# Transposed patches of a depthwise convolution stored channel by channel instead of position by position, and the attention weights prepared ahead of the depthwise stage

## The chip, the cores and the metric

The kernel runs on the 8 cores of one Trainium2 chip. Each core works on its own 2 of the 16 images and has all the weights; the cores do not talk to each other. The metric is the device time of the slowest core in microseconds (us), as the median of several executions.

## What is computed

The input x is 16 images of 64 channels and 56 x 56 pixels. Two blocks follow each other, each behind a group normalisation (32 groups, so pairs of channels) and each added to its own input:

```python
def conv_block(x, ...):                 # x is normalised by groups
    rep = silu(bn(conv3x3(x, w3)) + bn(conv1x1(x, w1)))
    y = rep + conv7x7(x, dw7, groups=64) + conv7x7(x, dwk, groups=64)
    return silu(bn(y))

def attention_block(x, ...):            # linear attention, 8 heads of 8
    q, k, v = xs @ Wq, xs @ Wk, xs @ Wv
    Q, K = elu(q) + 1, elu(k) + 1
    KV = einsum('bshd,bshv->bhdv', K, v / L)
    Z = 1 / (einsum('blhd,bhd->blh', Q, K.sum(1)) + 1e-6)
    msg = layer_norm(einsum(Q, KV, Z) * L @ Wm)
    h1 = relu(concat([xs, msg]) @ W1)
    return xs + layer_norm(h1 @ W2)

x = x + conv_block(_gn(x), ...)
x = x + attention_block(_gn(x), ...)
```

The part that this change is about is the sum of the two depthwise 7 x 7 convolutions, which the kernel computes as one.

## The kernel before

Five engines run programs of their own, written out by hand, and meet at semaphores. What an engine does next is the order of the code, and a wait holds back everything behind it on that engine. The partitions hold 2 images x 64 channels, the free dimension the pixels.

**The depthwise convolution on TensorE.** The image is cut into bands of 8 rows and blocks of 8 x 8 outputs. A window of 8 rows x 14 columns around a block has 112 values for each image and channel. Transposes on TensorE (`transpose(g)`, 14 groups of 4 windows) bring them into a PSUM bank with the 112 window values on the partitions and 4 windows x 2 images x 64 channels along the free dimension. ScalarE rounds each group to fp16 into `t_hi` (`high(g)`), and VectorE puts the rest, the bank minus `t_hi`, in fp16 into `t_lo` (`low(g)`). `windows(tile, g)` names the place of a group in them: 8 positions (window x image, `q`) of 64 channels (`c`). `depthwise(k)` then does, for each of 8 channels of a bank, 6 matmuls: two bands (`s`), each with `t_hi` times the upper half of the taps, `t_hi` times their lower half and `t_lo` times the upper half. The weights that TensorE loads are 128 positions of one channel in `t_hi` or `t_lo`; what streams past them are the 64 columns of a table of taps, `bands`, read with a step of two fp16 values in 8 runs of 8. Each matmul has a weight load of its own. There are 64 channels, so 384 pairs of load and matmul, in 8 banks (`NBK`), of which 4 are in use at a time.

**Around it.** The 3 x 3 convolution is `convolve(t)`, 36 matmuls of 448 columns for each band of 8 rows, the two images side by side in the array. Bands 0 and 1 run before the depthwise stage (`CONV_AT`), 2 to 6 behind it. VectorE copies each depthwise bank out (`evacuate(k)`), the sync engine (SP) writes every two banks to DRAM (`y_dram`) and reads them back in image order into `yb` (`back(g)`, two loads for each of four groups). The loads of a group are issued behind the store of the next. VectorE then waits for all of `yb`, adds it to `rep` (`add_depthwise(t)`), ScalarE applies the second SiLU (`leave(t)`), and GpSimd or VectorE adds it to x. The second normalisation and the attention follow.

**The weights of the attention** are prepared on VectorE between the copies of the depthwise banks: the centred `wm_bd` and `w2c`, the scales `inv`, `sig_qk` and `sig_qkv`, `h_bias`, and the fp16 halves of the projections (`cut_halves`). They are used only in the attention, from about 120 us on.

A bank of the transposes becomes free for group g when `low(g - 4)` is done, and the depthwise stage starts when all `high` and `low` are.

Of the kernel before, what the change touches and what calls it, by code (L numbers as in the profile page):

```python
# [5 lines left out]
F32 = mybir.dt.float32  # L6
F16 = mybir.dt.float16
ALU = mybir.AluOpType
ACT = mybir.ActivationFunctionType
# [78 lines left out]
def conv_and_linear_attention(nc, x, taps, conv_in, att_in, out):  # L88
# [6 lines left out]
    with ctx:  # L95
# [63 lines left out]
        win_f = sb("win_f", [P, HB, PC, ROWS])  # L159
        t_hi = sb("t_hi", [KIN, TCOLS, C], F16)  # L160
        t_lo = sb("t_lo", [KIN, TCOLS, C], F16)
        y_all = sb("y_all", [P, C * BLK * BLK])
# [111 lines left out]
        def windows(tile, g):  # L274
            return tile[:, g * TGRP * IMGS:(g + 1) * TGRP * IMGS, :].rearrange("p q c -> p (q c)")

# [79 lines left out]
        def _(pool):  # L356
# [45 lines left out]
            for tile in (t_hi, t_lo):  # L402
                tail = tile[:, HB * STRIP:, :].rearrange("p q c -> p (q c)")
                nc.gpsimd.memset(tail.bitcast(F32), 0.0).then_inc(zeroed, 1)

# [74 lines left out]
        def _(act):  # L480
# [50 lines left out]
            def high(g):  # L531

                act.wait_ge(tr_ps, g + 1)
                nc.scalar.activation(windows(t_hi, g), bank[g % 4][0:KIN, :], ACT.Copy).then_inc(thi_done, 1)  # L534

# [7 lines left out]
            for t in range(HB):  # L543
                if t < NCH:
                    pad(t)
                if t == min(CONV_AT):
                    nc.scalar.preload_act_table(ACT.Silu)
                if t == 2:

                    act.wait_ge(w3_scaled, 1)  # L550
                    nc.scalar.activation(conv_w[:, 0, :, :], w3f, ACT.Copy).then_inc(w3_high, 1)
                for g in GROUPS_AT[t]:
                    high(g)
                if t in REP_AT:
                    convolved(REP_AT[t])
            convolved(2)
            convolved(3)
# [147 lines left out]
        def _(dve):  # L705
# [91 lines left out]
            def low(g):  # L797

                dve.wait_ge(thi_done, g + 1)
                nc.vector.tensor_tensor(windows(t_lo, g), bank[g % 4][0:KIN, :], windows(t_hi, g), ALU.subtract).then_inc(tlo_done, 1)  # L800

# [22 lines left out]
            for t in range(2, NCH):  # L824
# [5 lines left out]
                if t == 4:  # L830
                    biases()
            for t in range(NCH - 2, HB):
                for g in GROUPS_AT[t]:
                    low(g)

            def evacuate(k):

                dve.wait_ge(dw_ps, k + 1)
                nc.vector.tensor_copy(y_sb[:, k * BKC:(k + 1) * BKC, :].rearrange("p c f -> p (c f)"), bank[k % 4][0:NQ, :]).then_inc(yev_done, 1)  # L839

            dve.wait_ge(zeroed, 2)
            evacuate(0)

            step(nc.vector.reduce_sum(tmp[:, 5:6], wmf[:, :], AX.X))
# [5 lines left out]
            step(nc.vector.tensor_scalar(w2c[:, :], w2f[:, :], tmp[:, 6:7], None, ALU.add))  # L850
            evacuate(1)
            step(nc.vector.tensor_scalar(sig[:, 0:2], sig[:, 0:2], 1.0, None, ALU.max))
# [3 lines left out]
            step(nc.vector.tensor_tensor(sig_qk[:, :], sig[:, 0:1], sig[:, 1:2], ALU.mult))  # L856
            step(nc.vector.tensor_tensor(sig_qkv[:, :], sig_qk[:, :], sig[:, 2:3], ALU.mult))
            for k in range(3):
                step(nc.vector.tensor_scalar(qkv_f[:, k, :], qkv_f[:, k, :], inv[:, k:k + 1], None, ALU.mult))
            evacuate(2)  # L860
            for w in (w1f0, w1f1):
                step(nc.vector.tensor_scalar(w[:, :], w[:, :], inv[:, 3:4], None, ALU.mult))
            evacuate(3)
            for s, h in enumerate(halves):
                n = slice(s * C, (s + 1) * C)
                cut_halves(wq_w[h, 0, n], wq_w[h, 1, n], qkv_f[h, 0, :])
                evacuate(4 + s)
            kv_raw = qkv_f[:, 1:3, :].rearrange("p k n -> p (k n)")
# [3 lines left out]
            dve.sem_inc(weights, 1)  # L872
            for k in range(6, NBK):
                evacuate(k)

# [163 lines left out]
        def _(pe):  # L1039
# [64 lines left out]
            def depthwise(k):  # L1104
# [3 lines left out]
                for c in range(k * BKC, (k + 1) * BKC):  # L1108
                    if c % GRP == 0:
                        pe.wait_ge(band_in[c // GRP], 16 * ROWS)  # L1110
                    dst = bank[k % 4][:, (c % BKC) * BLK * BLK:(c % BKC + 1) * BLK * BLK].rearrange("p (c r) -> p c r", c=BLK)
                    for s in range(2):
                        windows = [tile[:, s * STRIP:s * STRIP + M, c] for tile in (t_hi, t_lo)]
                        taps = [bands[:, c, s * ROWS:s * ROWS + BLK * PITCH, half].rearrange("p (c r) -> p c r", r=PITCH)[:, :, 0:BLK]
                                for half in range(2)]
                        nc.tensor.matmul(dst, windows[0], taps[0], start=(s == 0), stop=False)  # L1116
                        nc.tensor.matmul(dst, windows[0], taps[1], start=False, stop=False)  # L1117
                        mm = nc.tensor.matmul(dst, windows[1], taps[0], start=False, stop=(s == 1))  # L1118
# [217 lines left out]
```

## Time and profile before

| | before |
|---|---|
| median of 3 runs | 195.45 us (193.99 to 197.13) |
| profiled execution, slowest core (core 7), span | 195.3 us |
| spans of the 8 cores in it | 187.3 to 195.3 us |
| busy: TensorE matmuls, weight loads, VectorE, ScalarE, GpSimd | 78%, 53%, 64%, 46%, 37% |
| depthwise stage on TensorE | from 52.4 to 87.1 us |

Busy shares are of the whole span. Matmuls are pipelined and their recorded ends are modelled, so a TensorE that is busy is not one at its peak: what a matmul costs is read from the distance between two starts, not from its length. Times inside the profile are counted from the first instruction of the core. The profiled execution is told by its span; 195.3 us is 0.15 us below the median of the runs.

### The profile page before, as it was taken

What the parts mean: (1) busy time and instruction counts of PE and PEld (TensorE: products, weight loads), DVE (VectorE), ACT (ScalarE), POOL (GpSimd) and SP (SyncE); (2) the same over time, 40 slices, a digit from 0 to 9 for tenths busy, and PEclk for the clock granted to TensorE, in tenths of its full rate; (3) what the DMA queues carried; (4) which work ended last, traced back from release to release, by engine and by line L of the source; (5) the groups of instructions that cost most, each with busy time, mean ns of one, the idle gap of its engine ahead of it and who ended that gap; (6) DMA issues with size and microseconds to landing.
All of it is one profiled execution on the core that took longest, in us unless ns stands there. A gap on an engine that the chain in (4) does not pass through costs nothing.

```text
span 195.3 us, 3335 instructions; the slowest of 8 cores (187.3 to 195.3 us)
## 1 busy us (share of the span) xinstructions
PE 152.4 (78%) x1251; PEld 102.8 (53%) x1251; DVE 124.5 (64%) x250; ACT 90.7 (46%) x171; POOL 71.7 (37%) x96
## 2 busy tenths in 40 slices
PE   1912883099999999999999749868779399979951
PEld 0802862056699999994555646535433044323320
DVE  0599999962525322420037755999769975999973
ACT  2131586205600000000359757988278338868762
POOL 8900399970500000000008604960256556624210
PEclk9995569559995555555999997999999759999999
DMA  5846999980001138558900000000000000011121
GB/s 118 250 158 115 156 163 147 175 156 5 16 0 32 54 78 90 125 43 147 98 7 0 0 0 3 0 3 2 0 3 0 0 0 0 20 42 57 54 95 66
DMA packets 17615, 12.09 MB, mean 62 GB/s; under 512 B 7288, under 2 KB 16056, under 8 KB 17600
## 3 DMA queue, kind: packets, MB, share of 16 engines
q1 hardware_dynamic: 17312, 11.06, 31.4%
q10 hardware_dynamic: 288, 0.83, 1.6%
q8 instruction: 10, 0.16, 0.4%
q14 instruction: 5, 0.04, 0.1%
HBM read 7.76 MB, written 3.30 MB: 57 GB/s over the span
## 4 chain that ended last, share of the span: by engine, by line
PE 46%; DVE 20%; SPq 9%; DMA 8%; issue 7%; ACT 7%; POOL 1%; DVEq 0%; ACTq 0%
PE bank L1099 12%; SPq L316 7%; PE bank L1116 6%; PE bank L1117 6%; PE bank L1118 6%; DMA pad<-moving 4%; DMA taps_raw<-taps 3%; PE bank L1246 3%; PE bank L1057 3%; DVE xs_lo L989 2%; DVE rep L880 2%; DVE y_all L921 2%; PE bank L1222 2%; PE bank L1255 2%; DMA table<-tab 2%
## 5 line engine op out<-in xcount | busy, mean ns | idle before, releaser
L1116 PE MATMUL bank<-arena,t_hi 112*128 112x64 f16 x128 | 34.5, 275 | 0.0
L1117 PE MATMUL bank<-arena,t_hi 112*128 112x64 f16 x128 | 34.5, 275 | 0.0
L1118 PE MATMUL bank<-arena,t_lo 112*128 112x64 f16 x128 | 34.4, 274 | 0.0
L1099 PE MATMUL bank<-pad,conv_w 128*64 128x448 f16 x252 | 29.9, 405 | 4.8 <-DMA pad<-moving 4.8
L539 ACT ACTIVATE rep<-bank,conv_b,conv_s 128x448 f32<-128x448 f32 x7 | 8.5, 1214 | 46.0 <-PE bank L1099 46.0
L1116 PEld LDWEIGHTS bank<-arena,t_hi 112*128 112x128 f16 x128 | 28.3, 221 | 0.4 <-issue 0.4
L1117 PEld LDWEIGHTS bank<-arena,t_hi 112*128 112x128 f16 x128 | 28.3, 221 | 0.0
L1118 PEld LDWEIGHTS bank<-arena,t_lo 112*128 112x128 f16 x128 | 28.3, 221 | 0.0
L1099 PEld LDWEIGHTS bank<-pad,conv_w 128*64 128x64 f16 x252 | 16.1, 125 | 17.7 <-issue 10.2
L1057 PE MATMUL bank<-ones 128*128 128x256 f16 x122 | 18.6, 318 | 4.9 <-POOL pair_off L381 4.3
L839 DVE COPY y_all<-bank 98x512 f32<-98x512 f32 x8 | 5.5, 692 | 23.9 <-PE bank L1118 23.9
L1057 PEld LDWEIGHTS bank<-ones 128*128 128x128 f16 x122 | 13.6, 115 | 8.4 <-POOL pair_off L381 4.3
L457 POOL TENSOR_TENSOR y_all<-y_all,arena 128x512 f32<-128x512 f32 (+3 forms) x8 | 8.2, 1024 | 21.8 <-ACT arena L611 21.8
L534 ACT ACTIVATE t_hi<-bank 112x512 f16<-112x512 f32 x14 | 7.8, 598 | 13.4 <-PE bank L1083 13.4
L880 DVE SCALAR_TENSOR_TENSOR rep<-yb,dw_scale,rep 128x448 f32<-128x448 f32 x7 | 5.9, 865 | 12.1 <-DMA yb<-y_dram 11.4
L433 POOL MEMSET arena<- 128x8 f32 x6 | 0.3, 108 | 35.9 <-PE bank L1118 35.9
L463 POOL TENSOR_TENSOR win_f<-arena,win_f 64x512 f16<-64x512 f32 (+3 forms) x8 | 8.6, 1078 | 12.8 <-DVE win_f L978 12.8
L438 POOL TENSOR_TENSOR xbuf<-xbuf,yb 128x448 f32<-128x448 f32 x6 | 7.4, 1238 | 16.0 <-ACT yb L561 15.9
L800 DVE TENSOR_TENSOR t_lo<-bank,t_hi 112x512 f16<-112x512 f32 x14 | 9.0, 685 | 6.2 <-ACT t_hi L534 5.9
L1083 PE MATMUL bank<-ident,win_f 128*112 128x128 f32 x56 | 9.5, 328 | 4.4 <-DVE win_f L790 4.2
L424 POOL TENSOR_TENSOR moving<-win_f,pad 64x448 f16<-64x448 f32 x7 | 10.1, 1436 | 7.1 <-ACT pad L528 5.7
L1246 PE MATMUL bank<-win_f,w2c 128*64 128x512 f32 (+3 forms) x16 | 7.2, 534 | 5.6 <-DVE win_f L996 3.3
(206 smaller groups left out, 358.5 us busy)
## 6 DMA issues: line engine op xcount, KB each, us to landing
arena<-table SPq DMA_DIRECT2D x16, 224.0 KB
y_dram<-y_all SPq DMA_DIRECT2D x4, 392.0 KB
yb<-y_dram SPq DMA_DIRECT2D x8, 196.0 KB, 6.1
xbuf<-x SPq DMA_DIRECT2D x3, 448.0 KB, 10.0
out<-xbuf SPq DMA_DIRECT2D x4, 256.0 KB, 2.0
pad<-moving SPq DMA_DIRECT2D x14, 58.0 KB, 6.5
conv_raw<-conv_in ACTq DMA_DIRECT2D x1, 456.0 KB, 6.5
att_raw<-att_in ACTq DMA_DIRECT2D x1, 352.0 KB, 9.1
```

What stands on the lines that cost most here:

```text
L316: sp.dma_start(dst, src).then_inc(band_in[g], 16)
L424: nc.gpsimd.tensor_tensor(by_halves(inside(low[h], t)), in_bands(t, h), by_halves(inside(high[h], t)), ALU.subtract).then_inc(pad_done, 1)
L463: nc.gpsimd.tensor_tensor(x1_lo[n % 2][h, 0:w], mn[n % 2][h, 0:w], x1_hi[n % 2][h, 0:w], ALU.subtract).then_inc(ml1_done, 1)
L800: nc.vector.tensor_tensor(windows(t_lo, g), bank[g % 4][0:KIN, :], windows(t_hi, g), ALU.subtract).then_inc(tlo_done, 1)
L880: nc.vector.scalar_tensor_tensor(rv, yb[:, cols(t)], dw_scale[:, 0:1], rv, ALU.mult, ALU.add).then_inc(y_done, 1)
L1057: nc.tensor.matmul(bank[5][:, 0:2 * P], idle[:, 0:P], idle, start=True, stop=True)
L1083: mm = nc.tensor.transpose(bank[g % 4][0:KIN, k * P:(k + 1) * P], window(g * TGRP + k), ident[:, :])
L1099: mm = nc.tensor.matmul(bank[6 + t % 2][h, 0:CH], conv_w[:, half, 3 * a + b, :], pads[img][:, t * ROWS + a:(t + 1) * ROWS + a, b:b + W], s ...
L1116: nc.tensor.matmul(dst, windows[0], taps[0], start=(s == 0), stop=False)
L1117: nc.tensor.matmul(dst, windows[0], taps[1], start=False, stop=False)
L1118: mm = nc.tensor.matmul(dst, windows[1], taps[0], start=False, stop=(s == 1))
L1246: nc.tensor.matmul(dst[0:C, 0:w], w2c[:, :], h0[:, 0:w], start=True, stop=True)
```

## The change

`t_hi` and `t_lo` keep their size, and their free dimension is turned from [position][channel] to [channel][position]. A column of weights was 64 fp16 values (128 bytes) from the next, and is now the next value. `high(g)` and `low(g)` now write 64 channels that lie 142 positions (284 bytes) apart, and `low(g)` reads `t_hi` so. The two memsets of the unused tail are now 64 pieces of 30 fp16 values each. The matmuls have the same shapes, number and order. On VectorE the first twelve lines of the attention's weights move ahead of the last six `low(g)`, a further nine instructions ahead of the first copy of a depthwise bank, and the last six behind the last copy.

```diff
-        t_hi = sb("t_hi", [KIN, TCOLS, C], F16)
-        t_lo = sb("t_lo", [KIN, TCOLS, C], F16)
+        t_hi = sb("t_hi", [KIN, C, TCOLS], F16)
+        t_lo = sb("t_lo", [KIN, C, TCOLS], F16)
...
         def windows(tile, g):
-            return tile[:, g * TGRP * IMGS:(g + 1) * TGRP * IMGS, :].rearrange("p q c -> p (q c)")
+            return tile[:, :, g * TGRP * IMGS:(g + 1) * TGRP * IMGS].rearrange("p c q -> p q c")
+
+        def transposed(g):
+            return bank[g % 4][0:KIN, :].rearrange("p (q c) -> p q c", c=C)
...
             for tile in (t_hi, t_lo):
-                tail = tile[:, HB * STRIP:, :].rearrange("p q c -> p (q c)")
-                nc.gpsimd.memset(tail.bitcast(F32), 0.0).then_inc(zeroed, 1)
+                nc.gpsimd.memset(tile[:, :, HB * STRIP:], 0.0).then_inc(zeroed, 1)
...
-                nc.scalar.activation(windows(t_hi, g), bank[g % 4][0:KIN, :], ACT.Copy).then_inc(thi_done, 1)
+                nc.scalar.activation(windows(t_hi, g), transposed(g), ACT.Copy).then_inc(thi_done, 1)
...
-                nc.vector.tensor_tensor(windows(t_lo, g), bank[g % 4][0:KIN, :], windows(t_hi, g), ALU.subtract).then_inc(tlo_done, 1)
+                nc.vector.tensor_tensor(windows(t_lo, g), transposed(g), windows(t_hi, g), ALU.subtract).then_inc(tlo_done, 1)
...
-                        windows = [tile[:, s * STRIP:s * STRIP + M, c] for tile in (t_hi, t_lo)]
+                        windows = [tile[:, c, s * STRIP:s * STRIP + M] for tile in (t_hi, t_lo)]
```

VectorE, from the last band of the padded image on, before. `t_lo<-bank,t_hi` is `low(g)`, `y_all<-bank` is `evacuate(k)`:

```order
55 L790 TENSOR_SCALAR win_f<-xbuf,x_stat 128x2x4x56
56 L794 TENSOR_SCALAR moving<-xbuf,x_stat 64x8x56
57 L800 TENSOR_TENSOR t_lo<-bank0,t_hi 112x512
...
62 L800 TENSOR_TENSOR t_lo<-bank1,t_hi 112x512
63 L839 COPY y_all<-bank0 98x512
64 L844 TENSOR_REDUCE tmp<-att_raw 128x1
...
69 L850 TENSOR_SCALAR w2c<-att_raw,tmp 128x64
70 L839 COPY y_all<-bank1 98x512
71 L852 TENSOR_SCALAR sig<-sig 128x2
```

The same place in the changed kernel:

```order
55 L793 TENSOR_SCALAR win_f<-xbuf,x_stat 128x2x4x56
56 L797 TENSOR_SCALAR moving<-xbuf,x_stat 64x8x56
57 L836 TENSOR_REDUCE tmp<-att_raw 128x1
...
68 L848 TENSOR_TENSOR sig_qkv<-sig_qk,sig 128x1
69 L803 TENSOR_TENSOR t_lo<-bank0,t_hi 112x8x64
...
74 L803 TENSOR_TENSOR t_lo<-bank1,t_hi 112x8x64
75 L853 TENSOR_SCALAR att_raw<-att_raw,inv 128x64 x3
76 L855 TENSOR_SCALAR att_raw<-att_raw,inv 128x128 x2
...
81 L863 COPY y_all<-bank0 98x512
```

The rows 64 to 76 of before (13 instructions, one row stands for two) now stand between the last padding and the next `low`, and the scaling and the halves of the query weights between the last `low` and the first copy. The eight copies then follow each other. Behind the last of them, in the changed kernel, `y_all<-bank3` is bank 7:

```order
86 L863 COPY y_all<-bank1 98x512
87 L863 COPY y_all<-bank2 98x512
88 L863 COPY y_all<-bank3 98x512
89 L806 CAST wkv_w<-att_raw 128x128
90 L807 TENSOR_TENSOR wkv_w<-att_raw,wkv_w 128x128
91 L806 CAST w1_w<-att_raw 128x128
92 L807 TENSOR_TENSOR w1_w<-att_raw,w1_w 128x128
```

Before, these casts stood ahead of the copies of banks 6 and 7. TensorE, ScalarE and SP keep their order.

## Rows read from the trace of the kernel before

**Rows 1.** The page: the chain that ended last, shares by line

```profile
PE bank L1099 12%; SPq L316 7%; PE bank L1116 6%; PE bank L1117 6%; PE bank L1118 6%; DMA pad<-moving 4%; DMA taps_raw<-taps 3%; PE bank L1246 3%; PE bank L1057 3%; DVE xs_lo L989 2%; DVE rep L880 2%; DVE y_all L921 2%; PE bank L1222 2%; PE bank L1255 2%; DMA table<-tab 2%
```

**Rows 2.** `t_hi`'s instructions: ns min/median/max, first and last start

```profile
L1116 PE MATMUL bank<-arena,t_hi x128: 248/276/290, 52.4 to 86.9; 112*128 112x64 f16 x128
```

**Rows 3.** Stretches: length, busy (count) of PE, PEld, DVE, ACT, POOL, clock, DMA

```profile
56.00:57.00 1.00, 1.00 (x15) 1.00 (x13) 0.00 (x0) 0.00 (x0) 0.00 (x0) 1.00 0.00 0
71.00:78.00 7.00, 7.00 (x80) 7.00 (x79) 1.16 (x4) 0.00 (x0) 0.00 (x0) 0.50 0.79 117
78.00:87.00 9.00, 9.00 (x102) 9.00 (x102) 2.94 (x8) 0.00 (x0) 0.00 (x0) 0.50 0.59 89
88.00:99.50 11.50, 11.50 (x100) 6.13 (x98) 0.15 (x2) 2.40 (x2) 0.00 (x0) 0.80 0.87 105
```

**Rows 4.** The page's groups: weight loads, busy us and mean ns

```profile
L1116 PEld LDWEIGHTS bank<-arena,t_hi 112*128 112x128 f16 x128 | 28.3, 221 | 0.4 <-issue 0.4
L1057 PEld LDWEIGHTS bank<-ones 128*128 128x128 f16 x122 | 13.6, 115 | 8.4 <-POOL pair_off L381 4.3 <-ACT sig L509 0.7 <-issue 0.4
```

**Rows 5.** The timeline of PE: start us, length us, instruction, idle before

```profile
120.28 0.29 PE L1155 MATMUL bank<-wkv_w,xs_hi 64*128 64x128 f16 x4
...
120.45 0.28 PE L1155 MATMUL bank<-wkv_w,xs_hi 64*128 64x128 f16 x4
...
123.02 0.38 PE L1044 MATMUL bank<-xs_hi,wq_w 128*128 128x512 f16 x1
...
135.98 0.20 PE L1042 MATMUL bank<-xs_hi,wq_w 128*128 128x64 f16 x1 [0.57 <-DVE y_all L923]
...
136.05 0.19 PE L1044 MATMUL bank<-xs_hi,wq_w 128*128 128x64 f16 x1
```

**Rows 6.** The chain in order of time: `convolve(0)` and `convolve(1)`

```profile
39.29 6.29 PE bank L1099 x36
...
48.89 3.57 PE bank L1099 x36
```

**Rows 7.** The timeline of VectorE and ScalarE ahead of the stage

```profile
40.98 1.19 DVE L794 TENSOR_SCALAR moving<-xbuf,x_stat 64x448 f16<-64x448 f32 x1
46.20 1.09 ACT L534 ACTIVATE t_hi<-bank 112x512 f16<-112x512 f32 x2 [10.40 <-PE bank L1083]
46.83 1.29 DVE L800 TENSOR_TENSOR t_lo<-bank,t_hi 112x512 f16<-112x512 f32 x2 [4.66 <-ACT t_hi L534]
...
48.76 2.04 ACT L534 ACTIVATE t_hi<-bank 112x512 f16<-112x512 f32 x4
...
49.39 2.48 DVE L800 TENSOR_TENSOR t_lo<-bank,t_hi 112x512 f16<-112x512 f32 x4 [1.27 <-ACT t_hi L534]
```

**Rows 8.** Groups with steps in their access: a write to `rep` with 32 bytes

```profile
L539 ACT ACTIVATE rep<-bank,conv_b,conv_s 128x448 f32<-128x448 f32 x7 | 8.5, 1214 | 46.0 <-PE bank L1099 46.0
```

**Rows 9.** The timeline of VectorE: `win_f` with steps of 32 bytes, `moving` without

```profile
20.32 0.69 DVE L790 TENSOR_SCALAR win_f<-xbuf,x_stat 128x448 f32<-128x448 f32 x1
21.05 0.52 DVE L794 TENSOR_SCALAR moving<-xbuf,x_stat 64x448 f16<-64x448 f32 x1
```

**Rows 10.** The timeline of VectorE: the attention's weights, first and last of 13

```profile
57.62 0.21 DVE L844 TENSOR_REDUCE tmp<-att_raw 128x1 f32<-128x64 f32 x1
...
61.35 0.69 DVE L839 COPY y_all<-bank 98x512 f32<-98x512 f32 x1 [2.02 <-PE bank L1118]
...
63.04 0.16 DVE L857 TENSOR_TENSOR sig_qkv<-sig_qk,sig 128x1 f32<-128x1 f32 x1
```

**Rows 11.** The timeline of SP: issues of the loads of `yb`

```profile
71.10 1.51 SPq L340 DMA_DIRECT2D yb<-y_dram  x2
```

**Rows 12.** The timeline behind the stage: VectorE and ScalarE

```profile
99.46 1.88 DVE L880 SCALAR_TENSOR_TENSOR rep<-yb,dw_scale,rep 128x448 f32<-128x448 f32 x3 [11.35 <-DMA yb<-y_dram]
...
101.48 3.45 ACT L561 ACTIVATE yb<-rep,t,rsq 128x448 f32<-128x448 f32 x3
...
113.06 0.62 DVE L896 TENSOR_TENSOR xbuf<-xbuf,yb 128x448 f32<-128x448 f32 x1 [0.74 <-ACT yb L561]
```

More of the change, by code:

```diff
@@ L831, in _ @@
                     biases()
[L832 to L839, printed above, removed]
             dve.wait_ge(zeroed, 2)
-            evacuate(0)
             step(nc.vector.reduce_sum(tmp[:, 5:6], wmf[:, :], AX.X))
@@ L850, in _ @@
             step(nc.vector.tensor_scalar(w2c[:, :], w2f[:, :], tmp[:, 6:7], None, ALU.add))
-            evacuate(1)
             step(nc.vector.tensor_scalar(sig[:, 0:2], sig[:, 0:2], 1.0, None, ALU.max))
@@ L857, in _ @@
             step(nc.vector.tensor_tensor(sig_qkv[:, :], sig_qk[:, :], sig[:, 2:3], ALU.mult))
+            for t in range(NCH - 2, HB):
+                for g in GROUPS_AT[t]:
+                    low(g)
             for k in range(3):
                 step(nc.vector.tensor_scalar(qkv_f[:, k, :], qkv_f[:, k, :], inv[:, k:k + 1], None, ALU.mult))
-            evacuate(2)
             for w in (w1f0, w1f1):
                 step(nc.vector.tensor_scalar(w[:, :], w[:, :], inv[:, 3:4], None, ALU.mult))
-            evacuate(3)
             for s, h in enumerate(halves):
@@ L866, in _, with evacuate @@
                 cut_halves(wq_w[h, 0, n], wq_w[h, 1, n], qkv_f[h, 0, :])
-                evacuate(4 + s)
+            def evacuate(k):
+                dve.wait_ge(dw_ps, k + 1)
+                nc.vector.tensor_copy(y_sb[:, k * BKC:(k + 1) * BKC, :].rearrange("p c f -> p (c f)"), bank[k % 4][0:NQ, :]).then_inc(yev_done, 1)
+            for k in range(NBK):
+                evacuate(k)
             kv_raw = qkv_f[:, 1:3, :].rearrange("p k n -> p (k n)")
@@ L872, in _ @@
             dve.sem_inc(weights, 1)
-            for k in range(6, NBK):
-                evacuate(k)
             def add_depthwise(t):
```

## The prediction, made before the changed kernel ran

> **What bounds the kernel now.** I read the chain that ended last first: its largest block beside the 3 x 3 convolution is the three matmul lines of the depthwise stage, 6% each, 18% of the span [rows 1]. Then the instructions on `t_hi`: the stage runs from 52.4 us without a gap to 86.9, so one matmul starts every 34.5 us / 127 / 3 = 90.6 ns, 34.8 us for the 384 [rows 2]. Next I ask what sets these 91 ns. The clock does not: a stretch at granted clock 1.00 shows 15 matmuls in 1 us, those at 0.50 show 80 in 7 us and 102 in 9 us; less the four or so that reach in from the stretch before, it is 11 a us in all three [rows 3]. Nor do the 64 columns: in `convolve` two matmuls run side by side, so 36 of 448 columns are 8064 columns, in 6.29 us at mostly the half clock and 3.57 us at the full one. That is 0.78 and 0.44 ns a column, 50 and 28 ns for 64 columns [rows 6]. The weight loads remain: a load from `t_hi`, 128 columns 128 bytes apart, lasts 221 ns, one of the same 128 columns stored side by side 115 ns [rows 4]. The record of the long one holds waiting too, since loads overlap, but it is the loads that differ.
>
> **The new pace of the stage.** The trace has the new form of matmul already. The last piece of the queries loads 128 adjacent columns on all partitions and streams 64: two steps take 0.07 us, 35 ns each [rows 5]. The keys and values load 128 adjacent columns on half of the partitions and stream 128: six matmuls in 0.17 us, 28 ns each [rows 5]. So adjacent weights arrive at least every 35 ns. The lower bound is 28 ns, both by these and by the columns at full clock. The upper bound is the longest mixed stretch, 54 matmuls from 120.28 to 123.02 us, 53 steps of 52 ns, in which six wide ones take most of the time [rows 5]; 64 columns at the half clock need 50 ns and are covered by it [rows 6]. I take 36 ns, since the row at 35 ns is the same instruction in everything but the step between the taps, and 384 x 36 ns = 13.8 us, 21.0 us less than now. I expect the clock to stay up: the keys and values around 120 us run at the burst pace, and 28 of each 36 ns would be columns, against 28 of 91 now, after which it fell.
>
> **What the scattered writes cost ahead of the stage.** No row has a step of 284 bytes. VectorE's write to `win_f` with steps of 32 bytes takes 0.69 us where the write of as many values without a step takes 0.52 us, 0.17 us for 448 values, 0.19 us for 512 [rows 9]. `low` has a read and a write of that kind: from 0.62 us each (2.48 us for four [rows 7]) to 1.0 us. For ScalarE the ends are 0.6 us, nothing, and 1.214 x 512/448 = 1.39 us, if all of the length of the SiLU with steps is due to its steps [rows 8]; I take the middle, 1.0 us, because that row has another function as well. The first eight `low` come before VectorE is free at 42.2 us (40.98 + 1.19) [rows 7], so that becomes 45.2. The start of `convolve(0)` at 39.29 us is set by DMAs of the padded image and not touched.
>
> **The moved preparation.** The 13 instructions take from 57.62 to 63.20 us, less a copy of 0.69 and a wait of 2.02: 2.9 us [rows 10]. Before, VectorE sat idle for 4.66 us ahead of the low of group 8 at 46.83 us [rows 7], and this idle time hides them alone. With the slower `low` it doesn't: 45.2 + 2.9 = 48.1 us, and behind these stand the six last `low`, for which the transposes of groups 12 and 13 and the whole stage wait. Six at 1.0 us end at 54.1. ScalarE needs 46.2 + 2 x 1.0, then about 1.5 us of SiLU and padding that stand between, then 4 x 1.0: 53.7, and the last `low` behind it 54.7. The stage starts at S = 54.8 instead of 52.4, a loss of 2.4 us. With no penalty it is 52.4 (42.2 + 2.9 = 45.1 is before 46.83). With 1.39 us for both it is 42.2 + 8 x 0.77 + 2.9 + 6 x 1.39 = 59.6, say 59.7, a loss of 7.3 us. What follows the last `low` (scales and query halves, some 2.3 us) ends 2.3 us into the stage, when bank 0, ready at 1.7, waits for its copy; with four banks TensorE needs it only at 6.9. The last six casts come behind the copy of bank 7, into VectorE's wait of 11.35 us for `yb` [rows 12]. The tail's memsets are twice as many values, some 2 us of GpSimd long before the stage. All three cost nothing.
>
> **What is late next.** Now `yb` arrives 12.3 us behind the stage (99.46 against 87.2) and the first `leave` starts 14.3 us behind it (101.48), because a cold `convolve` holds it; from there to the last addition at 113.06 it is 11.6 us, at ScalarE's own pace [rows 12]. With a short stage the round trip through DRAM no longer hides in it. The first load is issued at 71.10 us [rows 11], 1.3 us behind bank 3 (52.4 + 192 x 0.0906 = 69.8). From then on the DMA engines do 7 x 0.79 + 9 x 0.59 + 11.5 x 0.87 = 20.8 us of work [rows 3], all four groups of loads and two stores. So `yb` is there at the later of S + 384 p + 12.3 and S + 192 p + 1.3 + 20.8. At p = 36 ns these are S + 26.1 and S + 29.0: the DMA decides, and 2.9 us of the gain stay there. `yb` at 83.8, `leave` 0.7 us later, the last addition at 83.8 + 0.7 + 11.6 = 96.1 us instead of 113.06: 17.0 us less. Behind it the work is the same; TensorE's pause ahead of the second normalisation grows, but it already runs half clocked there today. From the span of 195.3 this gives 178.3 us, with the 0.15 us between this execution and the median **178.4 us**.
>
> **The rivals.**
> *A slower stream.* The pace settles at 52 ns, because the half clock comes all the same or the burst does not hold. Stage 20.0 us, `leave` at S + 34.3, last addition at S + 45.9 = 100.7: 12.4 us less, 183.1 us. For it speaks that the fast bursts are 24 and 3 matmuls long; against it that the present stage starts with 91 ns from the first matmul, without a fast burst, so that its limit is in each load.
> *A long stream of pairs is hardly faster, whatever the weights' layout.* The trace has no long one faster than 91 ns, only bursts. At 80 ns the stage takes 30.7 us, the last addition comes at S + 30.7 + 14.3 + 11.6 = 111.4, and 193.8 us is no measurable change; from 78 ns on the gain is lost in the 2.4 us and the noise.
> The Trainium skill, "TensorE: Matmul & The Clock Gate", section "Back-to-back issue gap", gives a stream of load and matmul pairs with 128 columns some 81 ns each, which would be 194.2 us by the same sum; this trace has 28 ns in bursts of 24 with 128 columns.
> *Slower than before: the taps set the pace.* They are read with a step of 4 bytes in runs of eight, which does not change; the row at 35 ns has adjacent columns there. If the 91 ns are theirs, only the costs remain: 2.4 us at my prices, 197.9 us, and 7.3 us at the upper ones, 202.8 us. It decides from 4 us of delay on. Against it speaks the length of the loads, 221 ns against 115.
> The Trainium skill, "SBUF — State Buffer", section "SBUF: two separate sides", says that reads run at full rate when at least two fall into the same 16-byte line; by this the weights, one to a line, are slow and the taps, four to a line, are not, and this rival would go. No row separates the two.
> *The writes at the upper price with the fast stage*: S = 59.7, 183.3 us, inside the forecast's case.
>
> **How the numbers follow.** Forecast, pace near 36 ns with any price of the writes: 0.62, from 174.6 us (28 ns, S = 52.4: `yb` at 79.9, last addition 92.2, 20.9 us less) to 183.3. Slower stream: 0.18, up to 188.0 with S = 59.7. Hardly faster: 0.08. The taps: 0.12, of which 0.05 stay within 2% and 0.07 go beyond. Two per cent, 3.9 us, is about what a measurement of this kernel can tell from no change. Faster by more: 0.80; within: 0.13; slower: 0.07. The range 174 to 188 us holds the first two cases, 0.80.
>
> **What would show it.** Distance between matmul starts near 36 ns and loads of about 100 ns; granted clock 1.00 through the stage; `high` near 1.0 and `low` near 1.0 us; start of the stage near 54.8; `yb` some 29 us behind that start, with the DMA engines full; the last addition 12.3 us behind `yb`. I would be wrong by most if the pace is the taps', or if the DMA round trip, packed closer, takes longer than the sum of its parts.

## The result, and the profile after the change

The change makes the kernel slower: 202.99 us (202.56 to 203.8, four runs) against 195.89 us (193.99 to 197.13) on the same chip, a ratio of 1.038 [1.032, 1.045]. The forecast was 178.4 us in a range of 174 to 188. Of one kernel below, e3_pairs, too many executions fell into a slower state that this program has on 8 cores, so it has no ratio.

The profiled execution has a span of 202.1 us on core 7. In the page's chain, where three matmul lines of the stage made up 18% [rows 1], one line of VectorE now leads, `low(g)`:

```profile
DVE 48%; PE 25%; DMA 9%; issue 8%; ACT 7%; POOL 1%; SPq 0%; DVEq 0%; ACTq 0%
DVE t_lo L803 16%; DMA y_dram<-y_all 3%; DMA yb<-y_dram 3%; PE bank L1054 3%; DVE bn L747 3%; PE bank L1113 3%; PE bank L1114 3%; PE bank L1115 3%; PE bank L1243 2%; DVE moving L797 2%; DVE rep L877 2%; DMA taps_raw<-taps 2%; DVE xs_lo L986 2%; DVE y_all L918 2%; DVE tab L732 2%
```

The instructions on `t_hi`, as ns min/median/max and the first and last start in us, answer to [rows 2, 4]. PEld is TensorE's weight load, PE its matmul:

```profile
L1113 PEld LDWEIGHTS bank<-arena,t_hi x128: 96/103/130, 75.2 to 92.3; 112*128 112x128 f16 x128
L1113 PE MATMUL bank<-arena,t_hi x128: 202/209/241, 75.2 to 92.3; 112*128 112x64 f16 x128
L536 ACT ACTIVATE t_hi<-bank x14: 2347/2437/2763, 25.0 to 67.2; 112x512 f16<-112x512 f32 x14
L803 DVE TENSOR_TENSOR t_lo<-bank,t_hi x14: 2381/2633/2725, 27.4 to 72.2; 112x512 f16<-112x512 f32 x14
```

The stage is half as long: from the first to the last start of one line are 381 of the 384 pairs, 17.1 us / 381 = 45 ns a matmul, so 17.3 us for 384 instead of 34.8. But it starts at 75.2 us instead of 52.4, because each of the 28 scattered writes takes about 2.5 us instead of 0.6 to 0.7. So it ends at 92.5 us instead of 87.1, and the DMA round trip then brings `yb` at 107.09 instead of 99.46 [rows 12].

The chain in order of time (start, length) shows the whole of it: the moved preparation, the last six `low`, the last copy, the round trip, the first additions and the last one:

```profile
55.84 0.23 DVE tmp L836
...
61.09 0.17 DVE sig_qkv L848
61.29 13.66 DVE t_lo L803 x6
...
92.66 0.70 DVE y_all L863
93.38 6.74 DMA y_dram<-y_all
...
100.48 6.59 DMA yb<-y_dram
107.09 0.70 DVE rep L877
107.81 1.26 ACT yb L564
...
119.36 0.64 DVE xbuf L893
```

From 55.8 us to the start of the stage nothing but VectorE is on this chain (and 0.25 us of issue). TensorE stands idle for 7.71 us of it, then for 1.19 and 1.99 us, with the last transposes and `convolve(1)` between. The granted clock is 1.00 at the start of the stage, falls to 0.50 at 75.6 us and is back at 1.00 at 79.0. The stretches (columns as in [rows 3]) show 42 matmuls in 2 us at 0.50, 50 in 2 us at 0.99, and 259 in 11 us at 1.00, so less the four or five that reach in from the stretch before, 53 ns at the half clock and 43 ns at the full one:

```profile
77.00:79.00 2.00, 2.00 (x42) 2.00 (x40) 0.83 (x2) 0.00 (x0) 0.00 (x0) 0.50 0.00 0
79.00:81.00 2.00, 2.00 (x50) 2.00 (x48) 0.69 (x1) 0.00 (x0) 0.00 (x0) 0.99 0.00 0
81.00:92.00 11.00, 11.00 (x259) 11.00 (x256) 3.46 (x5) 0.00 (x0) 0.00 (x0) 1.00 0.63 134
```

Cores 3 and 5 kept a granted clock of 1.00 through the stage; on them the 381 steps took 16.5 us instead of 17.1.

### The profile page after: what moved, and what is told of

It is laid out like the page before. It is cut to its first block, busy times and chain, and to the rows that moved or that the text cites. A ratio compares the mean times of both kernels' runs of the same rounds, so it can differ in the third digit from the quotient of the medians.

```text
span 202.1 us, 3331 instructions; the slowest of 8 cores (194.1 to 202.1 us)
## 1 busy us (share of the span) xinstructions
PE 138.0 (68%) x1251; PEld 86.4 (43%) x1251; DVE 149.1 (74%) x250; ACT 113.8 (56%) x171; POOL 77.1 (38%) x96
## 4 chain that ended last, share of the span: by engine, by line
DVE 48%; PE 25%; DMA 9%; issue 8%; ACT 7%; POOL 1%; SPq 0%; DVEq 0%; ACTq 0%
DVE t_lo L803 16%; DMA y_dram<-y_all 3%; DMA yb<-y_dram 3%; PE bank L1054 3%; DVE bn L747 3%; PE bank L1113 3%; PE bank L1114 3%; PE bank L1115 3%; PE bank L1243 2%; DVE moving L797 2%; DVE rep L877 2%; DMA taps_raw<-taps 2%; DVE xs_lo L986 2%; DVE y_all L918 2%; DVE tab L732 2%
## 5 line engine op out<-in xcount | busy, mean ns | idle before, releaser
L536 ACT ACTIVATE t_hi<-bank 112x512 f16<-112x512 f32 x14 | 32.6, 2516 | 7.6 <-PE bank L1080 7.6
L803 DVE TENSOR_TENSOR t_lo<-bank,t_hi 112x512 f16<-112x512 f32 x14 | 32.6, 2568 | 2.0 <-ACT t_hi L536 1.7
L1080 PE MATMUL bank<-ident,win_f 128*112 128x128 f32 x56 | 11.7, 372 | 23.9 <-DVE win_f L793 15.0
L1054 PE MATMUL bank<-ones 128*128 128x256 f16 x122 | 20.0, 334 | 4.9 <-POOL pair_off L384 4.3
L1080 PEld LDWEIGHTS bank<-ident,win_f 128*112 128x112 f32 x56 | 9.0, 181 | 26.6 <-DVE win_f L793 16.9
L1113 PE MATMUL bank<-arena,t_hi 112*128 112x64 f16 x128 | 17.3, 214 | 2.0 <-DVE t_lo L803 2.0
L1114 PE MATMUL bank<-arena,t_hi 112*128 112x64 f16 x128 | 17.4, 214 | 0.0
L1115 PE MATMUL bank<-arena,t_lo 112*128 112x64 f16 x128 | 17.4, 214 | 0.0
L426 POOL TENSOR_TENSOR moving<-win_f,pad 64x448 f16<-64x448 f32 x7 | 13.1, 1873 | 10.3 <-DVE moving L797 8.2
L1113 PEld LDWEIGHTS bank<-arena,t_hi 112*128 112x128 f16 x128 | 13.7, 107 | 2.4 <-issue 2.4
L440 POOL TENSOR_TENSOR xbuf<-xbuf,yb 128x448 f32<-128x448 f32 x6 | 7.3, 1232 | 17.1 <-ACT yb L564 17.0
L1114 PEld LDWEIGHTS bank<-arena,t_hi 112*128 112x128 f16 x128 | 13.7, 107 | 0.0
L1115 PEld LDWEIGHTS bank<-arena,t_lo 112*128 112x128 f16 x128 | 13.7, 107 | 0.0
```

The source lines that it names most:

```text
L426: nc.gpsimd.tensor_tensor(by_halves(inside(low[h], t)), in_bands(t, h), by_halves(inside(high[h], t)), ALU.subtract).then_inc(pad_done, 1)
L536: nc.scalar.activation(windows(t_hi, g), transposed(g), ACT.Copy).then_inc(thi_done, 1)
L803: nc.vector.tensor_tensor(windows(t_lo, g), transposed(g), windows(t_hi, g), ALU.subtract).then_inc(tlo_done, 1)
L1054: nc.tensor.matmul(bank[5][:, 0:2 * P], idle[:, 0:P], idle, start=True, stop=True)
L1080: mm = nc.tensor.transpose(bank[g % 4][0:KIN, k * P:(k + 1) * P], window(g * TGRP + k), ident[:, :])
```

## The experiments

The first question was which half of the change costs what: the reads of TensorE, the writes of ScalarE and VectorE, or VectorE's order. The later ones ask what in the writes is dear and what sets the new pace. "Start" is the first matmul of the stage on the slowest core; the pace is the distance between the first and last start of one line, over 381. A diff is against the changed kernel, and shows the lines that matter; "..." marks the rest.

### Same reads, other order of the writes

`e1_positions_inner` keeps the changed layout, but both engines write the 8 positions of a channel one after the other (16 bytes), then the next channel.

```diff
-            return tile[:, :, g * TGRP * IMGS:(g + 1) * TGRP * IMGS].rearrange("p c q -> p q c")
+            return tile[:, :, g * TGRP * IMGS:(g + 1) * TGRP * IMGS]
...
-            return bank[g % 4][0:KIN, :].rearrange("p (q c) -> p q c", c=C)
+            return bank[g % 4][0:KIN, :].rearrange("p (q c) -> p c q", c=C)
```

> The changed kernel with the loops of high and low turned: for each channel the 8 positions of a group are written side by side (16 bytes), and the PSUM bank is read with steps of 64 values instead. If the 2.4 to 2.7 us of a high or low are the price of writing (and reading) single fp16 values 284 bytes apart in SBUF: high and low fall below 1 us, the stage starts near 52 to 54 us instead of 75.2, its pace stays near 43 to 45 ns, total 178 to 182 us. If any access that hops is as dear, PSUM's too: high and low stay above 2 us and the total stays near 203 us.

Measured 183.21 us (181.33 to 184.19), ratio 0.932 [0.921, 0.944]. The tile rows of this kernel:

```profile
L1113 PE MATMUL bank<-arena,t_hi x128: 207/209/212, 52.9 to 69.4; 112*128 112x64 f16 x128
L536 ACT ACTIVATE t_hi<-bank x14: 583/600/605, 24.9 to 49.4; 112x512 f16<-112x512 f32 x14
L803 DVE TENSOR_TENSOR t_lo<-bank,t_hi x14: 677/681/693, 25.7 to 50.3; 112x512 f16<-112x512 f32 x14
```

The same values at the same addresses, in another order, cost 0.60 and 0.68 us, though PSUM is now read with steps of 64 values. So the price lies in the order of the writes, and with it gone the start is at 52.9 us and the time is below the kernel before.

### The reads alone

`e4_reads_only` writes each group as one contiguous run, so the depthwise convolution is not computed. VectorE's order is that of the change. The edit also turns the two memsets of the tail back into fp32 ones; what that does is told under `e5_order_only`.

```diff
-            return tile[:, :, g * TGRP * IMGS:(g + 1) * TGRP * IMGS].rearrange("p c q -> p q c")
+            return tile[:, :, :].rearrange("p c q -> p (c q)")[:, g * 512:(g + 1) * 512]
...
-                nc.gpsimd.memset(tile[:, :, HB * STRIP:], 0.0).then_inc(zeroed, 1)
+                nc.gpsimd.memset(tile[:, :, :].rearrange("p c q -> p (c q)")[:, NTG * 512:].bitcast(F32), 0.0).then_inc(zeroed, 1)
```

> High and low write their 512 values side by side as before, while the matmuls read 128 adjacent values as in the changed kernel, so what they multiply is no longer the patches of one channel and the depthwise convolution is not computed; order on VectorE as in the changed kernel. It shows the gain without the price. If the writes are all that went wrong: start of the stage 52 to 53 us, pace 43 to 45 ns, yb some 31 us behind the start, total 177 to 181 us. If the shorter stage brings little because the round trip through DRAM takes its place: above 188 us.

Measured 180.68 us (179.94 to 182.15), ratio 0.923 [0.916, 0.930]; `high` 597 and `low` 686 ns, stage from 53.8 to 70.3 us. Contiguous writes are no cheaper than those of e1. With fast writes and the moved preparation the new reads are worth 15 us, where the forecast had 17 with the costs of the writes already taken off.

### VectorE's order put back

`e2_weights_back` has the changed layout and the old places of the attention's weights.

```diff
+            for t in range(NCH - 2, HB):
+                for g in GROUPS_AT[t]:
+                    low(g)
...
+            evacuate(0)
...
+            evacuate(1)
...
-            for t in range(NCH - 2, HB):
-                for g in GROUPS_AT[t]:
-                    low(g)
...
+            evacuate(2)
...
+            evacuate(3)
...
-            for k in range(NBK):
-                evacuate(k)
```

> The changed kernel's layout with the attention's weights prepared where the kernel before has them, between the copies of the banks. In the changed kernel these 13 instructions take from 55.84 to 61.29 us between two low on the chain that ended last. If the scattered writes are the cause and the moved weights only add to them: 5 us less than the changed kernel, near 198 us, still slower than before. If the moved weights were the cause: at or below 196 us.

Measured 198.74 us (198.31 to 198.84), ratio 1.013 [1.005, 1.022]. The six last `low` start at 55.85 instead of 61.29 us, the stage at 70.0 instead of 75.2. The moved preparation costs some 5 us of start and 2.5% in this kernel. Most of the late start stays, and with it the gain of the reads is used up; whether this kernel is slower than before by 2% or by less is not decided.

### VectorE's order alone

`e5_order_only` is the other half: the layout of before with the order of the change.

```diff
-        t_hi = sb("t_hi", [KIN, C, TCOLS], F16)
+        t_hi = sb("t_hi", [KIN, TCOLS, C], F16)
...
```

> The kernel before with nothing but the attention's weights moved as in the changed kernel; patches stored as before. If the move is harmless by itself, because VectorE's wait ahead of the ninth low hides it: start of the stage within 1 us of before, total 195 to 197 us. If the 13 instructions are a cost of their own also with fast low: 198 us or more.

Measured 197.71 us (196.93 to 199.23, 10 runs), ratio 1.013 [1.009, 1.018]: less than 2%, but the interval leaves out 1. The profiled execution was the longest of the ten (199.23 us), and its slowest core is core 2, so core 2 of before is the one to compare. TensorE's timeline of before on core 2:

```profile
44.93 1.22 PE L1083 MATMUL bank<-ident,win_f 128*112 128x128 f32 x8 [0.19 <-DVE t_lo L800]
46.08 3.64 PE L1099 MATMUL bank<-pad,conv_w 128*64 128x448 f16 x36
49.65 0.29 PE L1116 MATMUL bank<-arena,t_hi 112*128 112x64 f16 x1
```

and of e5_order_only on the same core:

```profile
47.54 1.92 PE L1077 MATMUL bank<-ident,win_f 128*112 128x128 f32 x8 [3.82 <-DVE t_lo L800]
49.39 5.68 PE L1093 MATMUL bank<-pad,conv_w 128*64 128x448 f16 x36
55.01 0.28 PE L1110 MATMUL bank<-arena,t_hi 112*128 112x64 f16 x1
```

The last transposes come 2.6 us later, since the `low` that frees their bank stands behind the preparation. Late in the pause of 3.8 us the granted clock falls from 1.00 to 0.50 (stretches of e5, columns as in [rows 3]):

```profile
44.00:46.00 2.00, 0.00 (x0) 0.00 (x0) 1.79 (x7) 2.00 (x4) 0.78 (x1) 1.00 0.04 8
...
48.00:50.00 2.00, 2.00 (x11) 1.40 (x11) 1.88 (x3) 1.10 (x2) 0.00 (x0) 0.50 0.00 0
```

Transposes and `convolve(1)` then take 1.92 and 5.68 us instead of 1.22 and 3.64. 2.6 + 0.7 + 2.0 us make up 5.3 of the 5.4 us between 49.65 and 55.01. The preparation itself is longer than it was in [rows 10], and the VectorE rows of e5 show where:

```profile
42.69 1.00 DVE L836 TENSOR_SCALAR wm_bd<-att_raw,tmp 64x64 f32<-64x64 f32 x2
...
45.36 1.11 DVE L844 TENSOR_TENSOR sig_qk<-sig 128x1 f32<-128x1 f32 x1
46.50 0.16 DVE L845 TENSOR_TENSOR sig_qkv<-sig_qk,sig 128x1 f32<-128x1 f32 x1
```

Two neighbours with one value per partition take 1.11 and 0.16 us. GpSimd pads the last band in that stretch:

```profile
42.04 1.32 POOL L424 TENSOR_TENSOR pad<-win_f,moving 64x448 f16<-64x448 f32 x1
45.22 1.24 POOL L424 TENSOR_TENSOR moving<-win_f,pad 64x448 f16<-64x448 f32 x1 [1.86 <-ACT pad L528]
```

In the changed kernel the same is seen at other instructions: 1.23 us for `sig` at 58.03 and 1.07 us for `h_bias` at 59.50, with GpSimd at the padding from 57.98 and 59.31. Each of the three ends within 0.05 us of the end of GpSimd's instruction (46.47 and 46.46, 59.26 and 59.23, 60.57 and 60.56).

That VectorE waits there for GpSimd is seen more clearly at the start of the kernels, where GpSimd sets the tail of `t_hi` and `t_lo` to zero. The lines are `tab` and the second memset of the changed kernel, the same two of `e4_reads_only` with its shorter memsets, and `tab` on core 3 of the changed kernel, where the taps had arrived earlier and it came ahead of the memsets:

```profile
7.57 3.69 DVE L732 TENSOR_SCALAR tab<-dwt,tmp 64x49 f32<-64x49 f32 x1
9.52 1.70 POOL L406 MEMSET t_lo<- 112x1920 f16 x1
```

```profile
7.57 2.08 DVE L732 TENSOR_SCALAR tab<-dwt,tmp 64x49 f32<-64x49 f32 x1
8.72 0.90 POOL L406 MEMSET t_lo<- 112x960 f32 x1
```

```profile
5.81 0.26 DVE L732 TENSOR_SCALAR tab<-dwt,tmp 64x49 f32<-64x49 f32 x1
```

An instruction of 0.26 us lasts until the memsets end, at 11.2 or 9.6 us. On each of the 8 cores of all 14 kernels `tab` is over by 7.7 us or ends within 0.05 us of the second memset. What stands behind it is late by that: the first `high` starts at 24.96 us in the changed kernel, at 23.3 in e4 and before, at 20.07 on core 3. So the change pays 1.6 us for memsets of twice as many values. Not every instruction waits: on core 3 the scaling of the 3 x 3 weights, 0.76 us, took 0.76 beside the memset too. Which forms wait was not worked out.

### One tile of the two

`e7_high_only` stores `t_hi` by channel and `t_lo` by position.

```diff
-        t_lo = sb("t_lo", [KIN, C, TCOLS], F16)
+        t_lo = sb("t_lo", [KIN, TCOLS, C], F16)
...
```

> Only t_hi is stored channel by channel; t_lo stays position by position. Low then reads t_hi with steps of 284 bytes and writes side by side. If the price is that of writing single fp16 values: high 2.4 us, low 0.7 to 0.9 us. If reading them is as dear: low 2.4 us. Two of three matmuls load adjacent weights: a matmul every (2 x 43 + 91) / 3 = 59 ns if each load has its own pace. With ScalarE alone slow the stage starts near 62 to 66 us; total 193 to 197 us.

Measured 195.58 us (192.95 to 197.84), ratio 0.997 [0.992, 1.001], no change. Its tile rows separate the read from the write:

```profile
L1113 PE MATMUL bank<-arena,t_hi x128: 201/213/220, 63.2 to 84.7; 112*128 112x64 f16 x128
L536 ACT ACTIVATE t_hi<-bank x14: 2397/2577/2741, 24.9 to 59.1; 112x512 f16<-112x512 f32 x14
L803 DVE TENSOR_TENSOR t_lo<-bank,t_hi x14: 1069/1082/1099, 27.4 to 61.9; 112x512 f16<-112x512 f32 x14
```

VectorE still reads `t_hi` with steps of 284 bytes, and takes 1.08 us, 0.4 more than without. ScalarE still writes so, and takes 2.58. The read is the small part and the write the large one. The pace is 21.5 us / 381 = 56 ns, between those of the two layouts.

### What makes a write dear

All of these change only how channels are grouped in the layout.

`e3_pairs` stores two channels side by side: writes of two values (4 bytes), the next pair 568 bytes away, weights with a step of 4 bytes.

```diff
+        t_hi = sb("t_hi", [KIN, C // 2, TCOLS, 2], F16)
...
+            return tile[:, :, g * TGRP * IMGS:(g + 1) * TGRP * IMGS, :].rearrange("p a q b -> p q a b")
```

> Layout [pair of channels][position][channel in the pair]: writes are runs of two fp16 values (4 bytes), weights are read with a step of 4 bytes. If the price is paid once for each run: high and low near 1.2 to 1.5 us, half of the changed kernel's. If 2-byte elements are what is dear, whatever lies beside them: still 2.4 us. Pace of the matmuls: 45 ns if a step of 4 bytes is free for weight loads, up to 91 ns if any step is dear. Total 183 to 190 us with both good ends, above 205 us with both bad ones.

Measured 183.9 us (181.15 to 184.74). Compared by its instructions: `high` 616 ns, `low` 691 ns, pace 43 ns. Two values together cost nothing extra, however far the next pair is.

`e8_singles_32_bytes` writes lone values 32 bytes apart (groups of 16 channels, one channel after the other).

```diff
+        t_hi = sb("t_hi", [KIN, C // 16, TCOLS, 16], F16)
...
+            return tile[:, :, g * TGRP * IMGS:(g + 1) * TGRP * IMGS, :].rearrange("p a q b -> p a b q")
```

> Layout [16 channels][position][channel of the 16], written for one channel after the other, so that single fp16 values lie 32 bytes apart instead of 284, and the weights are loaded with steps of 32 bytes. If a lone 2-byte write is dear at any distance: high and low 2.4 us. If it is the distance: 0.6 to 1.2 us. Pace of the matmuls: 91 ns if one value in each 16 bytes is slow for the loads, 43 ns if 32 bytes are still near enough.

Measured 208.8 us, one run. Its rows:

```profile
L1113 PE MATMUL bank<-arena,t_hi x128: 229/248/261, 74.1 to 98.1; 112*128 112x64 f16 x128
L536 ACT ACTIVATE t_hi<-bank x14: 2319/2392/2762, 24.9 to 66.3; 112x512 f16<-112x512 f32 x14
```

PSUM is read here in the same steps as in e1, so the write is what is dear, and a step of 32 bytes is as dear as one of 284.

`e8b_eights` has groups of 8 channels, written eight values at a time, weights 16 bytes apart.

```diff
+        t_hi = sb("t_hi", [KIN, C // 8, TCOLS, 8], F16)
...
```

> Layout [8 channels][position][channel of the 8]: writes are runs of 8 fp16 values (16 bytes), weights are loaded with a step of 16 bytes. High and low 0.6 and 0.7 us. Pace of the matmuls between that of 4 bytes (43 ns) and that of 32 bytes (63 ns): near 63 ns if every value in a piece of 16 bytes of its own is slow, near 43 ns if the distance counts.

Measured 190.02 us (189.85 and 190.2):

```profile
L1113 PE MATMUL bank<-arena,t_hi x128: 230/232/259, 57.0 to 80.3; 112*128 112x64 f16 x128
L536 ACT ACTIVATE t_hi<-bank x14: 577/595/599, 24.9 to 52.2; 112x512 f16<-112x512 f32 x14
```

`e11_singles_8_bytes` writes lone values 8 bytes apart (groups of 4, one channel after the other).

```diff
+        t_hi = sb("t_hi", [KIN, C // 4, TCOLS, 4], F16)
...
+            return tile[:, :, g * TGRP * IMGS:(g + 1) * TGRP * IMGS, :].rearrange("p a q b -> p a b q")
```

> Groups of 4 channels: a channel's positions lie 8 bytes apart, and both engines still write one fp16 value at a time, now with two of them in each 16 bytes (at 32 and at 284 bytes there was one, in 2.3 to 2.7 us). If a lone 2-byte write is dear wherever it goes: high and low stay at 2.3 to 2.6 us, the stage starts near 74 us and the time is 200 to 208 us. If what is dear is one value to each 16 bytes: high 0.60 and low 0.69 us, the stage starts at 53 to 57 us and the time is 180 to 190 us. The distance between matmuls is 43 ns at a step of 4 bytes and 61 ns at 16: at 8 bytes, with two weights in each 16 bytes, the same thought gives 43 to 50 ns, a limit by mere distance about 52.

Measured 187.58 us, one run:

```profile
L1113 PE MATMUL bank<-arena,t_hi x128: 207/211/227, 61.3 to 78.2; 112*128 112x64 f16 x128
L536 ACT ACTIVATE t_hi<-bank x14: 1268/1294/1411, 24.9 to 56.3; 112x512 f16<-112x512 f32 x14
L803 DVE TENSOR_TENSOR t_lo<-bank,t_hi x14: 1252/1310/1373, 26.3 to 58.2; 112x512 f16<-112x512 f32 x14
```

Neither thought was right: not free and not 2.4, but 1.3 us. Per value the lone writes cost 4.7 ns at 32 bytes (2.39 us / 512), as much at 284 (2.44 us), and 2.5 ns at 8. Two values share 16 bytes there, so it is about 5 ns for each 16 bytes touched. At 4 bytes the kernel before has such a write (on 64 partitions, out of SBUF): a cast of 330 values into every other fp16 place, 0.35 us, 1.06 ns each:

```profile
L730 DVE CAST tab<-tab x1: 350/350/350, 9.7 to 9.7; 64x330 f16<-64x330 f32 x1
```

and pairs, which fill 4 bytes, pay nothing though each stands alone in its 16 bytes. Most of this fits a cost for writing half of a 4-byte word, once for each 16 bytes; but that would make 1.25 ns of the cast's 1.06. The runs show these prices; the mechanism is a guess.

The Trainium skill, "SBUF — State Buffer", section "SBUF: two separate sides", asks for at least two accesses to each 16-byte line for full bandwidth. e8 and e3 agree; the 1.3 us with two lone values to a line don't, and for these the measurement decides.

### What sets the new pace

`e9_taps_adjacent` is e1 with the 64 streamed values side by side, without the step of 4 bytes and without the gaps between the 8 runs. They are not the taps, so the depthwise convolution is not computed.

```diff
-                        taps = [bands[:, c, s * ROWS:s * ROWS + BLK * PITCH, half].rearrange("p (c r) -> p c r", r=PITCH)[:, :, 0:BLK]
+                        taps = [bands[:, c, s * ROWS:s * ROWS + BLK * PITCH, :].rearrange("p f h -> p (f h)")[:, half * 64:half * 64 + 64].rearrange("p (c r) -> p c r", r=BLK)
```

> The kernel with positions written side by side (e1_positions_inner), with the 64 values that stream past the weights read side by side instead of with a step of 4 bytes in runs of eight; they are other values than the taps, so the depthwise convolution is not computed. It asks why a matmul starts every 43 ns and not every 35 ns as in the row of the queries. If the step of the taps costs 8 ns: 35 to 37 ns. If the weight load sets the pace: still 43 ns.

Measured 181.93 us, one run:

```profile
L1113 PE MATMUL bank<-arena,t_hi x128: 193/193/203, 56.2 to 67.3; 112*128 112x64 f16 x128
```

11.1 us / 381 = 29 ns a matmul, near the bursts in [rows 5]. So with the weights close together the spread of the taps sets 43 ns; the step and the gaps went together and are not told apart. The time is no shorter than e1's, but the stage starts 3.3 us later on the slowest core (56.2 us against 52.9). On core 0 it starts at 52.9 us in both kernels, and the addition that waits for `yb` starts 6.0 us earlier, in e1 and in e9:

```profile
85.83 1.88 DVE L877 SCALAR_TENSOR_TENSOR rep<-yb,dw_scale,rep 128x448 f32<-128x448 f32 x3 [13.63 <-DMA yb<-y_dram]
```

```profile
79.82 1.88 DVE L877 SCALAR_TENSOR_TENSOR rep<-yb,dw_scale,rep 128x448 f32<-128x448 f32 x3 [13.04 <-DMA yb<-y_dram]
```

The stage is 5.4 us shorter there, so `yb` follows its end.

With it the steps between weights read: 2 bytes 43 ns (e1), 4 bytes 43 to 44 (e3, e10), 8 bytes 44 (e11), 16 bytes 61 (e8b), 32 bytes 63 (e8), 128 bytes 91 [rows 2]. Up to 8 bytes the taps cover the weights; from 16 on, one weight to each 16 bytes, the weights decide. Why 128 bytes cost more than 32 is open.

### The combinations

`e6_inner_weights_back` is e1 with e2's order of VectorE, `e10_pairs_weights_back` is e3 with it (the layout with pairs, and the copies of the banks again between the weights):

```diff
+        t_hi = sb("t_hi", [KIN, C // 2, TCOLS, 2], F16)
...
+            evacuate(0)
...
+            evacuate(1)
...
```

> The kernel with positions written side by side (e1_positions_inner), with the attention's weights back between the copies of the banks. If the moved weights hold back the last low by a microsecond there: 182 us, 1 us less. If in the short stage the copies of the banks are now the ones held back, and with them the stores to DRAM: 184 us or more. No difference beyond 0.5% if both are hidden.

Measured 180.43 us (178.72 to 181.04), ratio 0.920 [0.913, 0.927]: 2.8 us below e1, but the intervals overlap, so that the order gains anything here is not shown.

> The kernel with pairs of channels (e3_pairs) and the attention's weights back between the copies of the banks. It is the other candidate for the best version. If the moved weights cost through TensorE's pause and its clock, as in the kernel with the order alone: 180 to 181 us, 3 us less than with pairs alone and as fast as with positions side by side (180.43 us).

Measured 179.07 us (178.86 to 180.04), ratio 0.917 [0.911, 0.923]. This is the fastest kernel of the study, though e6 can't be told from it. It is 8% below the kernel before and 12% below the changed one. Its tile row and its chain of waits, from the last copy of a bank on:

```profile
L1119 PE MATMUL bank<-arena,t_hi x128: 207/209/213, 51.4 to 68.0; 112*128 112x64 f16 x128
```

```profile
68.33 0.70 DVE y_all L842
69.05 7.17 DMA y_dram<-y_all
...
76.58 6.00 DMA yb<-y_dram
82.60 0.70 DVE rep L883
```

The stage ends at 68.3 us, and 13.5 us of two transfers through DRAM follow. The memsets are still the long ones here (`tab` takes 3.68 us on this core); no run joins this kernel with the short ones.

## Why the prediction was wrong

**What failed: "What the scattered writes cost ahead of the stage".** It took 1.0 us each, with 1.39 as the upper end. They take 2.4 to 2.6 us on either engine (median). The ends came from rows whose steps are of fp32 values, or of SiLU writes [rows 8, 9], and these fill 4 bytes each. The row that the step needed, a lone 2-byte value with 16 bytes to itself, wasn't among those it had, and the upper end was no bound. The later start can be summed. The preparation began at 55.84 us instead of 45.2. In e1, with the same memsets and fast writes, it began at 43.86, so the slow writes of the first eight groups cost 12.0 us where the forecast had 3.0. The six last `low` took 13.66 us instead of 6.6. That is 9.0 + 7.1 = 16.1 us of the 20.4 between S = 54.8 and 75.2. With cheap writes (e1) the start is 52.9 and the time 183.2, inside the forecast's range.

**Also too small: "The moved preparation".** 2.9 us became 5.4 (55.84 to 61.25), 2.5 us of the 20.4. In the change it lay wholly on the path, since the slow `low` had taken the idle time. But e5 shows that the order costs 1.3% even with fast writes, where the prediction had it hidden by an idle time of 4.66 us. That idle time was read on the slowest core alone. On core 7 `convolve(0)` ended late; on core 2 of before the idle time is only 1.85 us ahead of the same `low`:

```profile
44.09 1.29 DVE L800 TENSOR_TENSOR t_lo<-bank,t_hi 112x512 f16<-112x512 f32 x2 [1.85 <-ACT t_hi L534]
```

and with 4.4 us of work moved ahead of it that core is the slowest in e5's profile.

**Put at nothing: the memsets.** "All three cost nothing" holds for the other two as far as the runs show. The memsets "long before the stage" held back `tab` and all behind it by 1.6 us: the preparation begins at 43.86 us in e1 and at 42.25 in e4. These 1.6 us, the 2.5 of the preparation and the 16.1 of the writes are 20.2 of the 20.4.

**Right in kind, off in size: "The new pace of the stage".** The loads with 128-byte steps set the 91 ns, and the taps' rival is refuted: e1, e4 and the changed kernel run at 43 to 45 ns. But 36 ns was too fast. The row at 35 ns was the same instruction "in everything but the step between the taps", and e9 shows that their step, with the gaps, was the difference, 43 against 29 ns. The clock held at 1.00 through the stage in e1. In the changed kernel it was at 0.50 from 75.6 to 79.0 us, behind a pause of 1.99 us, which costs 0.6 us against the cores that kept 1.00.
The Trainium skill, "TensorE: Matmul & The Clock Gate", section "Back-to-back issue gap", has some 81 ns for a stream of such pairs with 128 columns. Here they stream 64 columns, and long ones run at 43 and 29, so the rival drawn from it is refuted too; no long run here has 128.

**Right in kind, the sum rough: "What is late next".** The round trip through DRAM is what is late. The sum with the measured 45 ns gives S + 8.6 + 1.3 + 20.8 = S + 30.7; measured is 107.09, S + 31.9. In e4 it is 85.81, S + 32.0. But the DMA engines were not full: from the issue of the first load at 85.83 us to 107.09 their share is 0.89. And the chain goes through the last copy, its store and its load, 14.6 us behind the end of the stage where the forecast had 12.3. e9 agrees with the chain: with the stage 5.4 us shorter `yb` comes 6.0 us earlier, where the sum has it depend on the first half of the stage alone and gives 2.7. From `yb` to the last addition it is 119.36 - 107.09 = 12.3 us, as predicted. The forecast of 178.3 for the span, 20.4 us of later start, 2.9 us of later `yb` behind it and 0.5 us at the end make 202.1, the measured span.

The rival of "the taps set the pace" gave 197.9 to 202.8 us, near what was measured, by a mechanism that didn't happen: in it the gain was absent, while here it was there and was lost again, most of it to the writes.

## What to carry to other kernels

A layout that lets one engine read adjacent values is bought with the order in which another writes them: keep at least two fp16 values together in each write (e3, e10), or reverse the loops so that the run is the innermost (e1), and the read side gains just as much. Price a write by rows with the same element size, and where none exists, give it an open upper end. Before work is moved into an engine's idle time, read that idle time on every core, not only the slowest; here the order of the writes turned 4% slower into 7% faster, and that of some twenty small instructions was worth 1.3% with cheap writes (e5) and 2.5% with dear writes (e2). And see what else runs beside a piece of work that looks harmless: the longer memsets on GpSimd held VectorE for 1.6 us more.

## What the runs showed of the hardware

- A lone 2-byte write costs ScalarE and VectorE alike 4.7 to 5.1 ns a value at steps of 32 and 284 bytes, 2.5 ns at 8; runs of 4 bytes or 16 bytes cost nothing extra (0.60 to 0.69 us for 512 values), at 568 bytes between them too. A read by VectorE with steps of 284 bytes adds 0.4 us for 512 values.
- TensorE's pairs of 128-column loads and 64-column matmuls run for 11 us at 29 ns with both operands adjacent, at 43 ns with the taps 4 bytes apart in 8 runs, and at 61 to 91 ns with weights 16 to 128 bytes apart.
- Some VectorE instructions last until the GpSimd instruction beside them ends: 0.26 us became 2.08 beside memsets of 0.90 us each and 3.69 beside memsets of 1.70, and 0.16 us became 1.1 to 1.2 beside tensor operations. Others, at 0.76 us, were not held.
